# One transformer layer on eight cores: V projected for two pairs of heads at once

**Profile.** The page is one execution under the profiler, slowest core; times in us unless marked ns, Lnnn a source line. Parts: engine busy times, 40 slices in busy tenths (PEclk is TensorE's granted clock), DMA queues, the critical chain, the costliest instruction groups (busy, mean ns, idle before and its releaser), DMA issues.

```text
span 1373.5 us, 32505 instructions; the slowest of 8 cores (1364.8 to 1373.5 us)
## 1 busy us (share of the span) xinstructions
PE 1336.7 (97%) x12316; PEld 965.2 (70%) x12316; DVE 724.1 (53%) x1465; ACT 473.4 (34%) x591; POOL 61.2 (4%) x86
## 2 busy tenths in 40 slices
PE   6998999999999999999999999999999999999997
PEld 5675888898888888888888888754444444444443
DVE  5773555543544544534534534336565666776664
ACT  3553423423433433433433432431212222222323
POOL 1001100100100100100100000100000000000000
PEclk8999999999999999999999999999999999999999
DMA  9999734643553463462462469898888995443345
GB/s 209 267 202 155 132 88 155 121 112 112 109 119 113 96 127 94 105 139 84 96 162 74 93 155 200 119 293 221 239 218 241 225 188 186 150 144 123 123 138 169
DMA packets 152276, 209.29 MB, mean 152 GB/s; under 512 B 88384, under 2 KB 130496, under 8 KB 138432
## 3 DMA queue, kind: packets, MB, share of 16 engines
q1 hardware_dynamic: 108832, 164.19, 39.7%
q0 software_dynamic: 43296, 43.03, 21.5%
HBM read 181.54 MB, written 47.19 MB: 167 GB/s over the span
## 4 chain that ended last, share of the span: by engine, by line
PE 90%; DMA 4%; DVE 3%; issue 2%; ACT 1%; SPq 0%; POOL 0%; DVEq 0%; ACTq 0%; POOLq 0%
PE P_j L1672 24%; PE P_j L1686 12%; PE P_f L1889 9%; PE P_O L1731 9%; PE P_a L1750 8%; PE P_b L1750 8%; PE P_s L1707 8%; PE P_f L1932 5%; DMA RAW<-wqkv 3%; PE P_j L1606 1%; PE P_x L1872 1%; PE P_O L1606 1%; PE P_j L1598 1%; DMA xiob<-x 1%; PE P_f L1905 1%
## 5 line engine op out<-in xcount | busy, mean ns | idle before, releaser
L1425 ACT ACTIVATE EX<-P_s,cbuf 128x1024 bf16<-128x1024 f32 (+2 forms) x320 | 315.0, 986 | 500.8 <-PE P_s L1707 498.7
L1731 PEld LDWEIGHTS P_O<-VR,EX 128*128 128x128 bf16 x2176 | 146.2, 98 | 70.1 <-issue 19.3
L1731 PE MATMUL P_O<-VR,EX 128*128 128x129 bf16 x2176 | 176.6, 221 | 7.4 <-DVE AS L1042 4.7
L1707 PE MATMUL P_s<-KQ 128*128 128x512 bf16 (+3 forms) x640 | 170.2, 348 | 0.0
L1672 PE MATMUL P_j<-SR,TT 128*128 128x256 f16 x896 | 110.4, 273 | 0.0
L1672 PE MATMUL P_j<-XT,RAW 128*128 128x256 bf16 x896 | 108.1, 273 | 0.0
L1379 ACT ACTIVATE sst<-sst,cbuf 128x1 f32<-128x1 f32 x48 | 14.1, 294 | 242.6 <-DVE sst L862 168.4
L1672 PEld LDWEIGHTS P_j<-XT,RAW 128*128 128x128 bf16 x896 | 85.6, 98 | 9.1
L1672 PEld LDWEIGHTS P_j<-SR,TT 128*128 128x128 f16 x896 | 85.6, 98 | 9.1
L1750 PE MATMUL P_a<-XB,AT 128*128 128x512 bf16 x384 | 87.1, 379 | 0.0
L1750 PE MATMUL P_b<-XB,AT 128*128 128x512 bf16 x384 | 85.3, 379 | 0.0
(11 more groups left out here) (178 smaller groups left out, 1916.3 us busy)
## 6 DMA issues: line engine op xcount, KB each, us to landing
SR<-s_d SPq DMA_DIRECT2D x24, 1536.0 KB, 7.4
RAW<-wqkv POOLq DMA_DIRECT2D x48, 512.0 KB, 18.5
xr<-x SPq DMA_DIRECT2D x16, 1024.0 KB, 7.9
x_d<-xr SPq DMA_DIRECT2D x16, 1024.0 KB, 6.5
xiob<-x SPq DMA_DIRECT2D x13, 1024.0 KB, 11.5
xr<-x_d SPq DMA_DIRECT2D x11, 1024.0 KB, 8.1
out<-xr SPq DMA_DIRECT2D x10, 1024.0 KB, 5.1
att_d<-ATs SPq DMA_DIRECT2D x28, 256.0 KB, 3.1
```

The source lines that it names most:

```text
L1425: a.activation(ex(g)[:, 0:w], P_s[:, 1024 * (g % 2):1024 * (g % 2) + w], AF.Exp, bias=EBIAS, scale=QSCALE).then_inc(act_exp, 1)
L1707: ins = pe.matmul(P_s[:, c:c + n], kt(u, a, key), qt(u, a, 128 * q0), start=True, stop=True)
L1731: ins = pe.matmul(o_acc(q), e[:, c:c + 128], vt(u, a, key), start=(first and m == 0 and q % 2 == 0), stop=closes(u, j, m, q))
```

**Starting point.**

| | before |
|---|---|
| median of 3 runs | 1387.07 us |
| the profiled execution | 1375.01 us |
| its span on the slowest core | 1373.5 us |
| TensorE matmul busy | 1336.7 us (97%) |
| VectorE busy | 724.1 us (53%) |
| ScalarE busy | 473.4 us (34%) |
| projections of Q and K (line 1672) in the chain that ended last | 24% of the span |
| projections of V (line 1686) in it | 12% |
| all of TensorE in it | 90% |
| waits for DMA in it | 4% |

**Computes.**

```python
q, k, v = split(layernorm(x) @ w_qkv)             # 16 heads of 128
att = softmax(causal(q @ k.T / sqrt(128))) @ v     # per head
x = x + layernorm(att @ w_out)
y = layernorm(x)
base = y @ weight.T
probs = softmax(y @ router_w.T); top 2 of 8, renormalised
x = x + layernorm(base + 2 * sum_e w_e * (y @ lora_A[e].T) @ lora_B[e].T)
```

**Patch.** Pairs 1, 3 and 5 project V for their own heads and for those of the next pair: the stationary tokens are the same, and the moving weights are 256 columns, two runs of 128 from the two weight buffers. The next pair's V goes to a staging tile, is stored to the chip's memory after each unit and loaded into the ring when pairs 2, 4 and 6 need it; these pairs have 14 atoms for each unit in place of 21, and pairs 1, 3 and 5 have 28. In pairs 2, 4, 6 the projection ends two steps before the unit does. The weights of these pairs are loaded with the V pieces first. T3 is now made first and T2 from it, and T1 overwrites the block W12 in the weight buffer. V's sums move from behind blocks 1 and 2 of a pair's first unit to behind blocks 3 to 6. Pair 1's sums for Q and K move from behind unit 3's blocks 1 to 5 to behind its blocks 3, 4 and 5 and unit 4's block 0.

```diff
+def shares_v(p):
+    return p in (1, 3, 5)
+def has_v(p):
+    return p not in (2, 4, 6)
...
 def n_atoms(u):
-    return 24 if u == 3 else 21
+    if u == 3:
+        return 24
+    if not has_v(u // 4):
+        return 14
+    return 28 if shares_v(u // 4) else 21
...
     if g == 4:
-        return (range(0, 7), range(7, 14), range(14, 18), range(18, 21))[j]
+        cut = {14: (0, 7, 14, 14, 14), 21: (0, 7, 14, 18, 21), 28: (0, 7, 14, 21, 28)}[n]
+        return range(cut[j], cut[j + 1])
+    if n == 14:
+        g -= 2
+        j = min(j, g)
+        return range(-(-n * j // g), min(n, -(-n * (j + 1) // g)))
     return range(-(-n * j // g), -(-n * (j + 1) // g))
...
+        def store_v(u):
+            s.wait_ge(dve_ev, done(u))
+            if u >= 12:
+                s.wait_ge(ld_v[u % 4], 16 * (u // 8))
+            s.dma_start(out=v_d[u % 4].rearrange("p (k f) -> p k f", f=128),
+                        in_=VR[:, VS_AT:VS_AT + 1032].rearrange("p (k f) -> p k f", f=129)[:, :, 0:128]).then_inc(st_v, 16)
+        def load_v(u):
+            s.wait_ge(pe_av, FIRST[4 * (u // 4) - (4 if u % 4 == 0 else 0)])
+            s.wait_ge(st_v, 16 * (4 * (u // 8 - 1) + u % 4 + 1))
+            o = (u % KRING) * 1032
+            s.dma_start(out=VR[:, o:o + 1032].rearrange("p (k f) -> p k f", f=129)[:, :, 0:128],
+                        in_=v_d[u % 4].rearrange("p (k f) -> p k f", f=128)).then_inc(ld_v[u % 4], 16)
         for u in range(NU):
+            if u >= 4 and shares_v(u // 4):
+                store_v(u)
+            if u % 8 == 7 and u < 31:
+                load_v(u + 1)
+            if u % 8 == 0 and u > 0:
+                for i in (1, 2, 3):
+                    load_v(u + i)
...
-            for k in (4, 0, 5, 1, 2, 3):
+            for k in ((4, 0, 5, 1, 2, 3) if has_v(p) else (2, 3, 4, 0, 5, 1)):
                 load_w(p, k)
...
         def sum_w(p, name, what):
...
             for k in {"Q": (0, 4), "K": (1, 5), "V": (2, 3)}[what]:
                 wait_w(v, p, k)
+                if what == "V" and shares_v(p):
+                    wait_w(v, p + 1, k)
...
         def sums_after(u, b):
             if u == 3:
                 if b == 0:
                     v.wait_ge(act_xln, NT)
                     sum_x(0, "S1")
+                elif b == 1:
                     sum_x(0, "S2")
-                elif b == 1:
                     sum_x(0, "S4")
-                    sum_w(1, "T1", "Q")
                 elif b == 2:
-                    sum_w(1, "T1", "K")
-                    sum_w(1, "T2", "Q")
-                elif b == 3:
-                    sum_w(1, "T2", "K")
                     sum_x(0, "S3")
-                elif b == 4:
-                    sum_w(1, "T3", "Q")
-                    sum_w(1, "T3", "K")
                 else:
-                    sum_w(1, "T4", "Q")
-                    sum_w(1, "T4", "K")
+                    name = {3: "T3", 4: "T2", 5: "T1"}[b]
+                    sum_w(1, name, "Q")
+                    sum_w(1, name, "K")
...
             elif u % 4 == 0:
-                if b == 0 and u > 4:
+                if b == 0:
                     sum_w(p, "T4", "Q")
                     sum_w(p, "T4", "K")
-                elif b == 1:
-                    sum_w(p, "T1", "V")
-                    sum_w(p, "T2", "V")
-                elif b == 2:
-                    sum_w(p, "T3", "V")
-                    sum_w(p, "T4", "V")
+                elif b in (3, 4, 5, 6) and has_v(p):
+                    sum_w(p, {3: "T3", 4: "T2", 5: "T1", 6: "T4"}[b], "V")
...
         def proj(u, k):
...
-                for m in range(2):
-                    o = 512 * (b % 2) + 128 * m
+                for m in tiles:
+                    o = 512 * ((blk(u, b) - 1) % 2) + 128 * r * m
                     for c in range(8):
-                        ins = pe.matmul(P_j[:, o:o + 128], x[:, c, 128 * m:128 * m + 128], w[:, c, :],
+                        ins = pe.matmul(P_j[:, o:o + 128 * r].rearrange("p (r f) -> p r f", r=r),
+                                        x[:, c, 128 * m:128 * m + 128], w[:, c, :, :],
                                         start=(STARTS[i] and m == 0 and c == 0),
                                         stop=(c == 7), skip_group_check=True)
```

More of the change, by code:

```diff
@@ L126, in evacuated, with n_portions @@
     return need
+def shares_v(p):
+    return p in (1, 3, 5)
+def has_v(p):
+    return p not in (2, 4, 6)
+def n_portions(u):
+    if u == 3:
+        return 6
+    return NPORT if has_v(u // 4) else NQK
+PORTIONS = {3: 0}
+for _u in range(3, NU):
+    PORTIONS[_u + 1] = PORTIONS[_u] + n_portions(_u)
 def blk(u, b):
-    return b + 1 if u == 3 else 6 + NPORT * (u - 4) + b + 1
+    return PORTIONS[u] + b + 1
 def done(u):
-    return blk(u, 5 if u == 3 else NPORT - 1)
+    return PORTIONS[u + 1]
 def n_atoms(u):
-    return 24 if u == 3 else 21
+    if u == 3:
+        return 24
+    if not has_v(u // 4):
+        return 14
+    return 28 if shares_v(u // 4) else 21
 def portion_ended(u, k):
@@ L145, in portion_ended @@
         return k // 4 if k % 4 == 3 else None
-    if k < 2 * NQK:
+    if k < 2 * NQK or shares_v(u // 4):
         return k // 2 if k % 2 == 1 else None
@@ L155 @@
 STARTS = (True, True, False, True, True, False, False)
-T_QK = {"T1": 2, "T2": 4, "T3": 6, "T4": 8}
-T_V = {"T1": 9, "T2": 10, "T3": 11, "T4": 12}
+T_QK = {"T3": 2, "T2": 4, "T1": 6, "T4": 8}
+T_V = {"T3": 9, "T2": 10, "T1": 11, "T4": 12}
+T_MADE = {1: 0}
+for _p in range(1, 8):
+    T_MADE[_p + 1] = T_MADE[_p] + (12 if has_v(_p) else 8)
 NPLAIN = 4
@@ L240, in build_program @@
     s_d = nc.dram_tensor("s_d", [4, 128, 6144], FP16, kind="Internal").ap()
+    v_d = nc.dram_tensor("v_d", [4, 128, 1024], BF16, kind="Internal").ap()
     att_d = nc.dram_tensor("att_d", [7, 4, 128, 1024], BF16, kind="Internal").ap()
@@ L260, in build_program @@
     ld_s = [sem("ld_s0"), sem("ld_s1")]
+    st_v = sem("st_v")
+    ld_v = [sem("ld_v%d" % k) for k in range(4)]
     st_att = [sem("st_att0"), sem("st_att1")]
@@ L324, in build_program @@
     XS = at("XS", [128, 32768], FP16, 0)
-    RAW = [at("RAW0", [128, 12288], BF16, 65536), at("RAW1", [128, 12288], BF16, 90112)]
+    RW = at("RW", [128, 24576], BF16, 65536)
+    RWT = at("RWT", [128, 24576], FP16, 65536)
     TT = at("TT", [128, 12288], FP16, 114688)
@@ L328, in build_program @@
     KQ = at("KQ", [128, 2 * KRING * 512 + 2 * 2 * 512], BF16, 163840)
-    VR = at("VR", [128, KRING * 4 * 258], BF16, 178176)
+    VS_AT = (208992 - 178176) // 2
+    VR = at("VR", [128, VS_AT + 1032], BF16, 178176)
     EX = at("EX", [128, ERING * 1024], BF16, 188512)
@@ L334, in build_program @@
     UQ3 = at("UQ3", [128, 512], F32, 206944)
[L335 to L339, removed]
+    cbuf = at("cbuf", [128, 544], U8, 211072)
+    sst = at("sst", [128, 8 * 32], F32, 211616)
+    srcp = at("srcp", [128, 8], F32, 212640)
     xioa = at("xioa", [128, 3 * 2048], F32, 65536)
@@ L496, in piece @@
     def piece(p, k):
-        return RAW[(p + 1) % 2][:, 2048 * k:2048 * k + 2048]
+        o = 12288 * ((p + 1) % 2) + 2048 * k
+        return RW[:, o:o + 2048]
     def w_sem(p, k):
@@ L503, in wait_w, with w_raw, v_pairs, t_sum @@
         e.wait_ge(w_sem(p, k), 16 * (p // 2 + 1))
[L505 to L510, removed]
+    def w_raw(name, p, what, whole=None):
         f, h = int(name[1]) - 1, int(name[2]) - 1
         if what == "V":
-            return piece(p, 2 + f).rearrange("p (c f) -> p c f", f=256)[:, :, 128 * h:128 * h + 128]
+            both = (RW if whole is None else whole)[:].rearrange("p (r x) -> p r x", r=2)
+            o = 2048 * (2 + f)
+            return both[:, 0:v_pairs(p), o:o + 2048].rearrange(
+                "p r (c f) -> p c r f", f=256)[:, :, :, 128 * h:128 * h + 128]
         k = {"Q": 0, "K": 1}[what] + 4 * h
-        return piece(p, k)[:, 1024 * f:1024 * f + 1024].rearrange("p (c f) -> p c f", f=128)
+        o = 12288 * ((p + 1) % 2) + 2048 * k + 1024 * f
+        return (RW if whole is None else whole)[:, o:o + 1024].rearrange("p (c f) -> p c f", f=128)
+    def v_pairs(p):
+        return 2 if shares_v(p) else 1
+    def t_sum(name, p, what):
+        if name == "T1":
+            return w_raw("W12", p, what, RWT)
+        o = 4096 * (int(name[1]) - 2) + 1024 * "QKV".index(what)
+        if what == "V":
+            return TT[:, o:o + 2048].rearrange("p (c r f) -> p c r f", r=2, f=128)[:, :, 0:v_pairs(p), :]
+        return TT[:, o:o + 1024].rearrange("p (c f) -> p c f", f=128)
     def w_block(name, p, what):
-        return t_sum(name, what) if name[0] == "T" else w_raw(name, p, what)
+        return t_sum(name, p, what) if name[0] == "T" else w_raw(name, p, what)
     def x_raw(name, q):
@@ L570, in v_view @@
     def v_view(u, a, h):
-        o = ((u % KRING) * 4 + 2 * h) * 258
-        return VR[:, o:o + 516].rearrange("p (k f) -> p k f", f=258)[:, :, 129 * a:129 * a + 128]
+        slot = (u % KRING) * 1032
+        o = slot + 516 * h + 129 * a
```

(86 more changed lines are left out.)

**Estimate beforehand.** TensorE, busy 97% of the span, was taken to bound the kernel; streaming -4, pair 1's sums -5, short steps +2.7 and +1, VectorE +1 gave about -4.5 us: 1382.5 us, range 1377 to 1389.

**Effect.** New time over old: 1.0079, so slower.

The changed kernel took 1399.11 us, the median of six runs, against 1387.51 us for the kernel before: a ratio of 1.0079 (95% interval 1.0063 to 1.0096). The ratio leaves out two executions of the changed kernel (1602 and 1615 us) and one of the kernel before (1512 us), in which the cores of one die had a lower clock than the others. The change makes the kernel slower by 0.8%, clear of the noise, and 1399 lies outside the predicted range of 1377 to 1389. The profiled execution took 1398.86 us.

The account below looks back on a forecast made before the run.

Parts of the forecast that it names:

- The stores and loads of V lie on queues with slack: Transfer queues for the new V stores and loads: they have slack; no term for them in the sum.
- Less streaming, 4 us: TensorE's V projection: a double-width portion replaces two for 0.05 us less; twelve units of seven give about 4 us.
- Pair 1's sums of weights made later, 5 us: Unit 3, sums behind later blocks: 2.6 us of TensorE idle time and 2.5 us of slow streaming won, 5 us.
- Waits in the steps of pairs 2, 4, 6 that have no projection, 2.7 + 1 us: Last two steps of units: second head's values wait about 0.9 us, three times, 2.7 us; exp waits elsewhere 1 us.
- VectorE's double V sums in units 4, 12 and 20, 1 us: VectorE: double V sums beside x sums in unit 4, waits there and in 12, 20 for V weights: 1 us added.
- The strongest way to the other side: Units 4, 12, 20: late V weights block VectorE, TensorE idles some 3 us and slows; about 1393 us; slower 0.11.
- The clock as a rival: Follow-up forecasts' rival: denser projections draw the clock to 0.83 without waits; S waits gone, still 1393 us or more.

**Why the prediction was wrong.**

The forecast was 1382.5 us, 4.5 us faster than before (its terms, -4 - 5 + 2.7 + 1 + 1, add up to -4.3); the kernel took 1399.11 us against 1387.51. The main cause is that the reload of the S tiles, the sums of x blocks that every projection needs, came late in the first unit of pairs 2, 4 and 6, because the new V store and load stand ahead of it on SyncE's queue while pair 3's, 5's or 7's weights are in flight. Moving that reload ahead of the V transfers, and nothing else, took the kernel from 1389.36 to 1376.68 us on one chip, 12.7 us, and the three waits (10.3 us on the slowest core, plus the half clock after two of them) were gone.

- **"The stores and loads of V lie on queues with slack": this step failed.** It put their cost at nothing and gave no reason. SyncE's issues left in program order, V store, V load, S reload. In unit 8 the reload left 8.0 us after the weights had begun to go out, where it had left after 2.9; its issue took 8.94 us instead of 0.50, and it landed after 24.4 us instead of 14.8. And TensorE needed it 28.6 us after the weights had begun instead of 33.5, as pairs 2, 4, 6 make no V. So 15.8 us to spare became 3.7 us too late: 5.0 us from the later issue, 9.6 from the slower landing, 4.9 from the work that is gone. By this sum, an estimate from one place on the slowest core, neither the queue (14.6) nor the missing work (4.9) would have used up the 15.8 us alone. Without the weights in flight the queue made no wait: with them held back a unit, the reload behind one V load landed in about 9 us and TensorE did not wait, but the one behind three V loads met the weights instead and TensorE waited 15.06 us, 41.4 us in three such places, for 1424.95 us in all.

- **What the idling costs beyond itself.** After the wait of 3.86 us, 32 matmuls took 6.1 us from start to start instead of 3.5, at half of the 2.4 GHz clock for most of it: 2.6 us more. After the wait of 3.09 us in unit 24 it was 1.3 us more, after 1.73 us in unit 16 nothing. So 8.7 us of waiting cost 12.6 us on that core. Before the change the wait of 3.10 us in unit 3 was paid twice in the same way: 8 matmuls of 512 columns took 3.62 us after it, where they take 1.89.

- **Less streaming, 4 us: about right.** A double-width portion takes 1.74 us where two single ones took 0.90 each. With the S reload put first, pairs 3 and 4 together took 211.6 us, from the start of unit 12's projection to that of unit 20's, of which 2.8 us are small waits in pair 4; before they took 210.2 with 0.4 us of such waits. Without these waits that is 1.0 us less for two pairs, so about 3 us in all, near the 4 that were counted. This is a subtraction in the traces; no run isolates it.

- **Pair 1's sums of weights made later, 5 us: right.** The kernel before with those sums alone moved took 1372.39 us against 1378.34, and the wait for the attention copy fell from 3.10 to 0.33 us.

- **Waits in the steps of pairs 2, 4, 6 that have no projection, 2.7 + 1 us: the mechanism was right, the size was half.** The wait for the second head's values was 1.33 us where 0.9 was counted, because the mask comes behind the attention copy on VectorE, and the waits for exp, masks and copies in the other short steps came to 1.5 us a pair, not 0.3. Together they are 2.8 us for each of these pairs, 2.4 more than the 0.4 that stood there before: 7.2 us in all instead of 3.7. One atom of 8 matmuls put into the first of these steps gave back 4.3 us (1376.68 to 1372.43).

- **VectorE's double V sums in units 4, 12 and 20, 1 us: too small for unit 4.** There VectorE makes these sums and the sums of x back to back (eight of 1.22 us each between 153 and 164 us), the attention copy comes behind them, and TensorE waits 0.8 to 2.7 us for it, on 4 of the 16 traced cores of the changed kernel with half of the clock for 3.4 us after it. Unit 4's projection took 39 to 41.5 us on the chip where the clock was otherwise granted, and the same work in units 12 and 20 takes 36.8 there, with no such wait above 0.3 us. No run moved these sums; this is read from the timelines.

- **The strongest way to the other side was named wrongly.** It let the next pair's V weights come late to VectorE, at 1393 us. In the changed kernel VectorE waited at most 0.4 us for them, in unit 4 alone (up to 1.8 us on a core with the S reload first and one atom moved). What came late was an older transfer, whose place behind the new ones the prediction had not looked at.

- **The clock as a rival.** In the profile of the first comparison the clock was granted at 0.81 in stretches with no wait before them, and the slowest core had 0.977 over the span. The kernel before was profiled in an execution of 1375.01 us, 12 us under its median, so its 0.989 is no measure for this. On another chip, with 0.988 to 0.994 on all cores, the changed kernel was still 1.05% slower than before, and both kernels took 10 to 12 us less there (1389.36 and 1375.19 us); so the clock is not what the change costs.

The sum: 12.7 us for the S waits, 7.2 for the small waits, some 2 to 4 in unit 4, less 3 for streaming and 5.9 for the sums, is 13 to 15 us on chips where the whole change measured 14.2 (1389.36 less 1375.19); on the first chip it measured 11.6. The 12.7 and the 5.9 come from runs that isolate them, the others from the traces.

One thing more follows from these runs. The kernel before with only pair 1's sums moved took 0.9964 of its time (0.9951 to 0.9977); the changed kernel with the S reload first and one atom moved took 0.997 (0.9941 to 0.9999), on another chip. So no run shows that projecting V for two pairs at once gains anything beyond what the moved sums give alone.

**What to carry to other kernels.**

A transfer added to an in-order queue is priced by what stands behind it, not by its own use or by the mean load of the queue: list, for the place where it is issued, the next transfer on that queue, when its reader needs it, and which large transfers are in flight then. Issue first what the bounding engine needs soonest. And where work is taken out of a stage, the transfers hidden under it lose their cover, and so do the short latencies (a copy, a mask, an exp) between its steps; one small piece of work left in such a step hid most of the longest of them here (1.33 us became 0.26).

**What the runs showed of the hardware.**

**Small pieces beside large ones.** A V transfer is 256 KB in runs of 256 B (the profile's packets under 512 B rose from 88384 to 113344). In the changed kernel the three V loads issued after the weights had landed took 5.1 to 5.7 us, but the one beside the weights took 22.9 us (the last line below counts one V store too):

```profile
L793 SPq DMA_DIRECT2D VR<-v_d x4: 574/1265/2714, 281.1 to 308.5; - x4
...
DMA to landing us min/median/max: 5.1/5.7/22.9
```

It landed at 304.0 us, 7.5 us after the V store ahead of it on the queue and 0.2 us after the last weight piece, and the S reload behind it 4.3 us later. In the two traces with the S reload put first, beside the same weights, this transfer of 1536 KB landed in 14.5 and 14.9 us, and the V load of 256 KB behind it in 27.5 and 26.9. That the small pieces are the reason is not shown: no run changed their size.

The Trainium skill, page "DMA: Bandwidth & Descriptors", section "Queues, rings and completion order", says that each engine takes turns between the queues that have work, a whole packet at a time. The trace fits this: a queue of short pieces got little beside one of long ones, and what was queued behind it waited too. How many pieces share a packet isn't seen in these runs.

**A clock of 0.81, by pairs of cores.** In the first profile of the changed kernel 8 matmuls of 256 columns took 1.23 us in places where they take 1.04, with no idle time before; the clock was granted at 0.81 there, in stretches of 4 to 15 us. From 150 to 160 us cores 0 to 3 were granted 0.87 on average and cores 4 and 5 the full clock; from 190 to 200 cores 0 and 1 had 0.92 and the other six 1.00. In the profile of the kernel before cores 4 and 5 alone have one such stretch, of 6.1 us at 157 us. In the traces from the two other chips there is none. The Trainium skill, page "TensorE: Matmul & The Clock Gate", section "Seeing it yourself", tells of a peak-current limit that takes a whole die to 13/16 of the clock. The level fits; here it came and went within some 15 us, and by two neighbouring cores rather than by dies, and the measurement decides.
